# A one-core kernel of mixer, attention and feed-forward layers: half of the first convolution goes from TensorE to VectorE, and parts of the prologue are put in another order

## The chip, the cores and the metric

The kernel runs on one core of a Trainium2 chip. A core has TensorE (PE in the rows, with its weight loads as PEld), VectorE (DVE), ScalarE (ACT), GpSimd (POOL), and SyncE (SP), from which this kernel issues its DMAs. The metric is the device time of one execution in microseconds (us); less is better.

## What is computed

The reference runs four layers on x of 2 x 1024 x 128 in float32, each on a layer norm of x and with a residual: a selective state-space mixer, a feed-forward layer, attention, and the feed-forward layer again. Only the mixer's start matters here:

```python
x = _rmsnorm(hidden_states, norm_w)            # of the layer norm of x
xz = jnp.einsum('bld,de->ble', x, W_in)        # 128 -> 2 * 256
x_in, z = jnp.split(xz, 2, axis=-1)
x_act = _silu(_causal_dwconv(x_in, conv_w))    # 4 taps along the sequence
x_db = jnp.einsum('ble,er->blr', x_act, W_x)   # 64 of dt, 16 of B, 16 of C
delta = jax.nn.softplus(jnp.einsum('blr,re->ble', dt_lr, W_dt) + b_dt)
# scan: h = exp(delta * A) * h + (delta * u) * B;  y = sum over n of h * C
```

## The kernel before

Each sequence is cut in two chunks of 512 positions. The 256 inner channels lie on partitions in two halves, h = 0 and h = 1. A chunk has 16 states. For each state n and half the kernel does this: TensorE spreads row n of B over all partitions with a selection matrix (`b_row`, a bf16 matmul, L1328, all into one PSUM bank), VectorE multiplies it with `du` (`drive`, L959), ScalarE takes exp(delta * A) (`decays`, L659), VectorE scans along the sequence (`scan`, L976), GpSimd multiplies with C (`products`, L506), and TensorE adds the product up in PSUM with an identity matrix (`y_sum`, L1334). B is kept as three bf16 parts that add up to its float32 value, in three groups of rows of the tile `b3`, so that one matmul gives B in float32.

Every engine runs its own program in order and waits on semaphores. The order is written out by hand. The list `ALONE` says what is done for chunk 0 before the first scan. `BESIDE[n]` says what each engine does besides state n; every engine goes through it and does the steps that are its own: "turn" is a transpose on TensorE (L1279), "turned" its copy on ScalarE, "x" two taps of the convolution as float32 matmuls (L1293), "z" the gate's matmul (L1299), "x1" two residual tiles on ScalarE, "silu" the activations of the next chunk with two table loads.

Chunk 0 before the first scan, in the kernel before: the first half of x lands, VectorE takes mean and variance (`moments`), GpSimd the inverse root (`root`, a power, L457), VectorE scales W_in by norm_w (L1096) and makes the four products of W_in and the convolution's taps (`wconv`, L1103), with the first half's `normalise` (L870) between the second and third. The convolution folds the taps into the weights: it is 4 matmuls for each half of the channels. Then come the transposes of chunk 1, the projection `xdb` (L1307), delta (`dt`, L1315), the split of B (`b3_high`, `b3_rest`, `b3_mid`, `b3_low`; L919 to L933), `du` (L941) and the first drives. While it waits for all that, VectorE also does the norm of the second half, the arguments of a sine and cosine (`trig`, L1110 to L1121), the diagonal matrices `diag_d` (L1129) and the coefficients of the feed-forward layer (L1132 to L1137).

## Time and profile before

| | |
|---|---|
| median of 3 runs | 443.07 us (442.58 to 443.31) |
| profiled execution, its time | 444.7 us |
| profiled execution, its span | 442.9 us |
| mean granted TensorE clock | 0.958 |
| busy: PE, DVE, ACT, POOL | 373.3, 379.5, 253.8, 236.8 us |

A row of a timeline gives the start, the length from the start of the first to the end of the last of x so many instructions, engine, line and operation with out<-in, and in brackets the idle time before it and what ended it. A float32 matmul stands in the rows as two passes, so a matmul with 512 columns is x2. A group of the page has the engine's busy time and the mean of one instruction. A row of stretches has, behind the length, each engine's busy time with its count, then the granted TensorE clock as a share of 2.4 GHz, the DMA share and GB/s. Idle time of an engine costs only where the next thing waits for that engine.

### The profile page before, as it was taken

What the parts mean: (1) busy time and instruction counts of PE and PEld (TensorE: products, weight loads), DVE (VectorE), ACT (ScalarE), POOL (GpSimd) and SP (SyncE); (2) the same over time, 40 slices, a digit from 0 to 9 for tenths busy, and PEclk for the clock granted to TensorE, in tenths of its full rate; (3) what the DMA queues carried; (4) which work ended last, traced back from release to release, by engine and by line L of the source; (5) the groups of instructions that cost most, each with busy time, mean ns of one, the idle gap of its engine ahead of it and who ended that gap; (6) DMA issues with size and microseconds to landing.
All of it is one profiled execution on the core that took longest, in us unless ns stands there. A gap on an engine that the chain in (4) does not pass through costs nothing. (4 is left out here: it accounts for less than half of the span.)

```text
span 442.9 us, 4870 instructions
## 1 busy us (share of the span) xinstructions
PE 373.3 (84%) x1408; PEld 213.8 (48%) x1408; DVE 379.5 (86%) x661; ACT 253.8 (57%) x442; POOL 236.8 (53%) x227
## 2 busy tenths in 40 slices
PE   0959979888796897949899879978798999899795
PEld 0414434333442345534355345635566765578664
DVE  5989989989899997699999999999977995456484
ACT  2266589446358475747556635535575775343682
POOL 5808757677468991049877847787931410002000
PEclk9988989999699899799999999999899999899998
DMA  6225422343023224001212260000000000000001
GB/s 193 73 81 162 144 96 101 143 140 97 1 70 126 90 83 120 1 1 48 76 67 67 76 143 1 1 1 0 1 1 0 25 0 15 11 0 2 0 1 48
DMA packets 18027, 25.54 MB, mean 58 GB/s; under 512 B 2192, under 2 KB 7120, under 8 KB 18000
## 3 DMA queue, kind: packets, MB, share of 16 engines
q1 hardware_dynamic: 18000, 25.23, 18.7%
q8 instruction: 11, 0.18, 0.2%
q14 instruction: 16, 0.13, 0.1%
HBM read 23.92 MB, written 1.31 MB: 57 GB/s over the span
## 5 line engine op out<-in xcount | busy, mean ns | idle before, releaser
L506 POOL TENSOR_TENSOR prod<-hs,c_all 128x512 f32<-128x512 f32 x128 | 163.2, 1298 | 65.7 <-DVE hs L976 48.5
L659 ACT ACTIVATE ps<-delta,a_sb 128x512 f32<-128x512 f32 x128 | 87.6, 691 | 73.7 <-DVE hs L976 72.9
L1334 PE MATMUL ps<-prod,ident 128*128 128x512 f32 x256 | 127.2, 617 | 2.3 <-POOL prod L506 1.0
L976 DVE TENSOR_TENSOR_SCAN hs<-ps,state,dbu 128x512 f32<-128x512 f32 x64 | 78.3, 1265 | 1.6 <-DVE dbu L959 0.9
L457 POOL TENSOR_TENSOR rstd<-var_eps,minus_half 128x4 f32<-128x4 f32 (+1 forms) x15 | 16.8, 1123 | 113.0 <-DVE var_eps L841 108.5
L976 DVE TENSOR_TENSOR_SCAN hs<-ps,dbu 128x512 f32<-128x512 f32 x64 | 74.3, 1204 | 2.4 <-issue 2.1
L959 DVE TENSOR_TENSOR dbu<-ps,du 128x512 f32<-128x512 f32 x112 | 72.0, 678 | 4.3 <-PE ps L1328 3.6
L1334 PEld LDWEIGHTS ps<-prod,ident 128*128 128x128 f32 x256 | 49.3, 197 | 53.3 <-issue 36.6
L1328 PE MATMUL ps<-b,bsel 96*128 96x512 bf16 x64 | 25.7, 401 | 36.1 <-DVE dbu L959 34.4
L1404 PEld LDWEIGHTS ps<-w_sb,u 128*128 128x128 f32 x256 | 34.1, 201 | 22.4 <-DVE u L1042 16.5
L1404 PE MATMUL ps<-w_sb,u 128*128 128x128 f32 x256 | 37.1, 291 | 8.3 <-DVE u L1042 8.2
L1387 PE MATMUL ps<-xnT,w_sb 128*128 128x512 f32 x64 | 37.6, 681 | 3.5 <-DVE u L1036 2.6
L1328 PEld LDWEIGHTS ps<-b,bsel 96*128 96x128 bf16 x64 | 6.2, 97 | 58.6 <-DVE dbu L959 52.8
L1455 PEld LDWEIGHTS ps<-ebuf,delta 128*128 128x128 f32 x256 | 31.0, 192 | 7.0 <-issue 6.8
L1036 DVE SCALAR_TENSOR_TENSOR u<-delta,coef,ps 128x512 f32<-128x512 f32 x32 | 23.9, 746 | 10.8 <-ACT delta L690 10.0
L1293 PE MATMUL ps<-xnT,wconv 128*128 128x512 f32 x64 | 32.1, 634 | 0.7 <-ACT xnT L581 0.7
L690 ACT ACTIVATE delta<-s2buf 128x512 f32<-128x512 f32 x32 | 20.1, 630 | 19.8 <-DVE s2buf L1028 19.8
L718 ACT ACTIVATE zs<-ps,negm 128x1024 f32<-128x1024 f32 x16 | 17.9, 1118 | 23.8 <-DVE negm L1076 23.8
L1455 PE MATMUL ps<-ebuf,delta 128*128 128x128 f32 x256 | 31.2, 275 | 0.0
L1435 PE MATMUL ps<-du 128*128 128x512 f32 x64 | 31.0, 610 | 0.0
L681 ACT ACTIVATE sbuf_<-ps,b_turns 128x512 f32<-128x512 f32 x32 | 21.7, 678 | 9.3 <-PE ps L1387 9.3
L1074 DVE TENSOR_REDUCE mx<-ps 128x1 f32<-128x1024 f32 x16 | 19.4, 1212 | 8.3 <-PE ps L1435 8.3
(124 smaller groups left out, 505.9 us busy)
## 6 DMA issues: line engine op xcount, KB each, us to landing
c_all<-bc_scratch SPq DMA_DIRECT2D x32, 512.0 KB, 3.8
b_rows<-bc_scratch SPq DMA_DIRECT2D x4, 1024.0 KB, 8.5
out_dram<-x_tok SPq DMA_DIRECT2D x4, 256.0 KB, 2.3
x_tok<-ttn_a_hidden_states_dram SPq DMA_DIRECT2D x2, 256.0 KB, 3.2
hs<-in_L_attn_a_conv_w_dram SPq DMA_DIRECT2D x1, 512.0 KB, 5.1
x_tok<-ttn_a_hidden_states_dram SPq DMA_DIRECT2D x1, 512.0 KB, 4.0
w_sb<-in_L_ffn_W_dram SPq DMA_DIRECT2D x2, 256.0 KB, 3.8
win_sb<-in_L_attn_a_W_in_dram SPq DMA_DIRECT2D x1, 256.0 KB, 4.3
```

The source lines that it names most:

```text
L506: g.tensor_tensor(prod[:, sl, :], hs[:, sl, :], c_row, ALU.mult).then_inc(prod_ready, 1)
L659: s.activation(ps[:, DA + h, :], delta[:, b, h, c * CH:(c + 1) * CH], ACT.Exp, scale=a_sb[:, h, bass.ds(i * NPT + r, 1)]).then_inc(dA_read ...
L959: v_.tensor_tensor(dbu[:, (2 * r + h) % SLOTS, :], ps[:, BB, :], du[:, b, h, c * CH:(c + 1) * CH], ALU.mult)\
L976: v_.tensor_tensor_scan(hs[:, sl, :], ps[:, DA + h, :], dbu[:, sl, :], initial, ALU.mult, ALU.add)\
L1036: v_.scalar_tensor_tensor(act_sb[:, sl, :], sn[:, sl, :], coef[:, f:f + 1], ps[:, UP[(U - units[0]) % 3], :], ALU.mult, ALU.add)\
L1293: ins = mm(ps[:, bank, :], wconv_v[:, tap, h, :], xnT[:, b, tap + c * CH:tap + (c + 1) * CH], start=(tap == 0), stop=(tap == KCONV - 1))
L1328: mm(ps[:, BB, :], flat(bsel[:, bass.ds(i * NPT + r, 1), :]), b3[:, b, c * CH:(c + 1) * CH], start=True, stop=True).then_inc(B_ready, 1)
L1334: mm(ps[:, YY + h, :], ident[:, :], prod[:, (2 * r + h) % SLOTS, :], start=is0(i) and r == 0, stop=True, skip_group_check=True).then_inc(y ...
L1387: mm(ps[:, UP[(U - first) % 3], :], w1_v[:, U % FC, :], xT_of(b)[:, cols(h)], start=True, stop=True).then_inc(hid_in_psum, 1)
L1404: ins = mm(ps[:, SUM[g_ % 2], i * D:(i + 1) * D], act_sb[:, U % SLOTS, i * P:(i + 1) * P], w2_sb[:, f, :], start=False, stop=(f == FC - 1) ...
L1435: ins = mm(ps[:, bank + t, :], kt, qT(b)[:, t * CH:(t + 1) * CH], start=True, stop=True)
L1455: ins = mm(ps[:, bank, 0:D], pT[:, par, i, :], vt[:, i, :], start=(i == 0), stop=(i == TILES - 1))
```

## The change

1. Half h = 1 of chunk 0 is no longer convolved on TensorE. TensorE makes one product of W_in with the normed x ("x_in", one matmul for four), and VectorE convolves it from PSUM with four operations (`taps_alone`), from a small new load of the taps. ScalarE then takes Silu in place.
2. B's three parts stand at partitions 0, 64 and 96, C at 32. The two lower parts are then one piece of 64 rows: the copy `b3_mid` is one for two, and `b3_rest` works on 64 rows.
3. The selection matrix `bsel` is made from the identity: two adds of 16 columns and one copy to 2048 columns, ahead of GpSimd's first root. Before it was a memset and three selects behind the third root.
4. Chunk 1's transposes ("turn", "turned") move from the prologue into `BESIDE[0]`. The norm of the second half (`norm_rest`) moves behind `taps_alone`, and the wconv products of h = 1 with it. The trig arguments' first five steps stand ahead of the first root's use, with theta loaded second. The coefficients move into `BESIDE[6]`.
5. In state 0 VectorE scans before it makes drive 1. The projection takes h = 1 first.
6. ScalarE copies the first transposes before it does exp of A.

TensorE from its first instruction on, before (xn: the normed x; wconv: weights with a tap; wproj: the projection; b and bsel: B's parts and the selection matrix):

```order
L1279 MATMUL ps<-ident,xn 128x128 [waits xn_ready,win_scaled,consts_made]
L1279 MATMUL ps<-ident,xn 128x128 x3
L1293 MATMUL ps<-xnT,wconv 128x512 [waits wconv_ready,side_copied]
L1293 MATMUL ps<-xnT,wconv 128x512 [waits wconv_ready] x3
L1293 MATMUL ps<-xnT,wconv 128x512 x4
L1279 MATMUL ps<-ident,xn 128x128 [waits side_copied,xn_ready]
L1279 MATMUL ps<-ident,xn 128x128 x3
L1307 MATMUL ps<-u,wproj 128x512 [waits side_copied,wproj_ready]
L1307 MATMUL ps<-u,wproj 128x512
L1315 MATMUL ps<-xdb,wdt_sb 128x512 [waits side_copied,mamba_w_loaded]
L1315 MATMUL ps<-xdb,wdt_sb 128x512 [waits side_copied]
L1328 MATMUL ps<-b,bsel 128x512 [waits b3_ready,diag_ready,consts_made]
```

TensorE, now:

```order
L1328 MATMUL ps<-ident,xn 128x128 [waits xn_ready,win_scaled,consts_made]
L1328 MATMUL ps<-ident,xn 128x128 x3
L1335 MATMUL ps<-xnT,win_sb 128x512 [waits side_copied]
L1349 MATMUL ps<-xnT,wconv 128x512 [waits wconv_ready,side_copied]
L1349 MATMUL ps<-xnT,wconv 128x512 [waits wconv_ready] x3
L1366 MATMUL ps<-u,wproj 128x512 [waits side_copied,wproj_ready]
L1366 MATMUL ps<-u,wproj 128x512 [waits side_copied]
L1374 MATMUL ps<-xdb,wdt_sb 128x512 [waits side_copied,mamba_w_loaded]
L1374 MATMUL ps<-xdb,wdt_sb 128x512 [waits side_copied]
L1387 MATMUL ps<-b,bsel 128x512 [waits b3_ready,diag_ready,consts_made]
L1387 MATMUL ps<-b,bsel 128x512 [waits dbu_ready] x2
L1328 MATMUL ps<-ident,xn 128x128 [waits side_copied,xn_ready]
```

Four of the convolution's eight matmuls are gone and one with win_sb (L1335) has come. The transposes of chunk 1 stood ahead of the projection (the second L1279); now they stand behind the third b_row (the last row). What follows them on TensorE now:

```order
L1328 MATMUL ps<-ident,xn 128x128 x3
L1355 MATMUL ps<-xnT,win_sb 128x512 [waits side_copied] x2
L1387 MATMUL ps<-b,bsel 128x512 [waits dbu_ready]
L1393 MATMUL ps<-prod,ident 128x512 [waits prod_ready] x2
L1349 MATMUL ps<-xnT,wconv 128x512 [waits side_copied]
```

Behind them stand the two z matmuls (L1355), and only then the b_row of state 3 (the next L1387).

ScalarE from the prologue's sine to state 1, before (ps<-delta,a_sb is `decays`, x_tok the residual tiles):

```order
L738 ACTIVATE trig<-trig 128x8 [waits trig_args]
L577 ACTIVATE u<-ps 128x512 [waits side_filled] x2
L581 COPY xnT<-ps 128x512 [waits side_filled]
L565 ACT_TABLE_LOAD
L581 COPY xdb<-ps 128x512 [waits side_filled]
L579 ACTIVATE delta<-ps,bdt_sb 128x512 [waits side_filled] x2
L562 ACT_TABLE_LOAD
L659 ACTIVATE ps<-delta,a_sb 128x512 [waits du_ready,a_ready]
L659 ACTIVATE ps<-delta,a_sb 128x512
L642 ACTIVATE x_tok<-x_tok,minus_mean_rstd,one_rstd 128x128 [waits xn_ready,x1_scales]
L642 ACTIVATE x_tok<-x_tok,minus_mean_rstd,one_rstd 128x128
L659 ACTIVATE ps<-delta,a_sb 128x512 [waits h_ready]
```

ScalarE, the same place now:

```order
L616 ACTIVATE u<-u 128x512 [waits convolved_alone]
L590 ACTIVATE u<-ps 128x512 [waits side_filled]
L578 ACT_TABLE_LOAD
L594 COPY xdb<-ps 128x512 [waits side_filled]
L592 ACTIVATE delta<-ps,bdt_sb 128x512 [waits side_filled] x2
L575 ACT_TABLE_LOAD
L675 ACTIVATE ps<-delta,a_sb 128x512 [waits du_ready,a_ready]
L675 ACTIVATE ps<-delta,a_sb 128x512
L594 COPY xnT<-ps 128x512 [waits side_filled]
L658 ACTIVATE x_tok<-x_tok,minus_mean_rstd,one_rstd 128x128 [waits xn_ready,x1_scales]
L658 ACTIVATE x_tok<-x_tok,minus_mean_rstd,one_rstd 128x128
L675 ACTIVATE ps<-delta,a_sb 128x512 [waits h_ready]
```

The copy of chunk 1's transposes (xnT) has gone from ahead of the softplus table to behind the decays of state 0, and the decays of state 1 (the last row) stand behind it.

The diff, without declarations, renames and lines that only move:

```diff
 ALONE = (
-    convolved(0, 0) + [("x_out", 0, 0)] + convolved(0, 1) + [("x_out", 0, 1), ("turn", 1), ("turned", 1), ("softplus_tables", 0)]
-    + [("xdb", 0), ("xdb_out", 0), ("dt", 0, 0), ("dt", 0, 1), ("softplus", 0)]
+    [("x_in", 0)] + convolved(0, 0) + [("taps", 0), ("x_out", 0, 1), ("x_out", 0, 0), ("softplus_tables", 0)]
+    + [("norm_rest", 0), ("xdb", 0), ("xdb_out", 0), ("dt", 0, 0), ("dt", 0, 1), ("softplus", 0)]
...
 BESIDE = [
-    [("z", 0, 0), ("z", 0, 1), ("x1", 0, 0)],
+    [("turn", 1), ("turned", 1), ("z", 0, 0), ("z", 0, 1), ("x1", 0, 0)],
...
-    outs("z", 1) + [("silu", 1), ("norm", 1, 4), ("root", 4)],
+    outs("z", 1) + [("silu", 1), ("norm", 1, 4), ("root", 4), ("coef", 0)],
...
+            sp.dma_start(theta[:, :], phases.rearrange("(p c) -> p c", c=FC)).then_inc(theta_loaded, 16)
             sp.dma_start(normw_sb[:, :], norm_w.rearrange("(p o) -> p o", o=1)).then_inc(win_loaded, 16)
...
+            pool.wait_ge(consts_made, 1)
+            g.tensor_tensor(sel[:, :], selected(B_ROWS[0]), selected(B_ROWS[1]), ALU.add).then_inc(sel_made, 1)
+            pool.wait_ge(sel_made, 1)
+            g.tensor_tensor(sel[:, :], sel[:, :], selected(B_ROWS[2]), ALU.add).then_inc(sel_made, 1)
+            pool.wait_ge(sel_made, 2)
+            g.tensor_copy(bsel[:, :, :], sel[:, :].unsqueeze(2).to_broadcast([P, NST, P])).then_inc(consts_made, 1)
...
-            chain.link(g.memset(bsel[:, :, :], 0.0))
-            for part in range(3):
-                ins = g.affine_select(out=bsel[:, :, :], in_=bsel[:, :, :], compare_op=ALU.not_equal, fill=1.0,
-                                      base=-32 * part, pattern=[[-1, NST], [0, P]], channel_multiplier=1)
...
+                    if (name, k, h) == ("x_out", 0, 1):
+                        act.wait_ge(convolved_alone, KCONV)
+                        s.activation(u[:, b, h, cols(k)], u[:, b, h, cols(k)], ACT.Silu).then_inc(side_copied, 1)
...
-                    v_.tensor_copy(b3[32:64, b, cols(k)], b3_rest[32:64, :]).then_inc(b3_mid_ready, 1)
-                    v_.tensor_copy(b3_mid[64:96, :], b3_rest[64:96, :]).then_inc(b3_mid_ready, 1)
+                    v_.tensor_copy(b3[B_ROWS[1]:, b, cols(k)], b3_rest[B_ROWS[1]:, :]).then_inc(b3_mid_ready, 1)
...
             def scan_state(q, i, r):
+                first = (q, i, r) == (0, 0, 0)
+                if first:
+                    scan(q, i, r)
                 if not (isinstance(i, int) and i * NPT + r == NST - 1):
                     drive(q, i + (r + 1) // NPT, (r + 1) % NPT)
...
+            def taps_alone():
+                dve.wait_ge(taps_loaded, 16)
+                dve.wait_ge(side_filled, DONE["x1", 0])
+                src, dst = ps[:, BANK[FIRST["x1", 0]], :], u[:, 0, 1, 0:CH]
+                v_.tensor_scalar(dst, src, taps[:, 1, KCONV - 1:KCONV], None, ALU.mult).then_inc(convolved_alone, 1)
+                for d in range(1, KCONV):
+                    dve.wait_ge(convolved_alone, d)
+                    v_.scalar_tensor_tensor(dst[:, d:], src[:, :CH - d], taps[:, 1, KCONV - 1 - d:KCONV - d], dst[:, d:],
+                                            ALU.mult, ALU.add).then_inc(convolved_alone, 1)
+            def norm_rest():
+                dve.wait_ge(x_rest_loaded, 16)
+                moments(0, HT, TILES)
+                twice_normed(HT, TILES)
+                normed_once()
+                scaled_taps(1)
+                root_known(1)
+                normalise(0, xn, rstd2, HT, TILES, xn_ready, HT)
+                step("norm", 0, 5)
...
+                elif name == "x_in":
+                    pe.wait_ge(side_copied, DONE["turn", k])
+                    mm(ps[:, side_bank(("x1", k), 0), :], win_v[:, 0, 1, :], xT_of(b)[:, cols(k)], start=True, stop=True)\
+                        .then_inc(side_filled, 1)
```

## Rows read from the trace of the kernel before

**Rows 1.** Stretch of the states of chunk 0: length, PE, PEld, DVE, ACT, POOL, clock, DMA.
```profile
28.00:92.00 64.00, 55.96 (x132) 24.36 (x133) 60.78 (x90) 44.13 (x90) 44.41 (x34) 0.92 0.41 133
```

**Rows 2.** Timeline of VectorE, from the first norm to drive 4.
```profile
4.84 0.17 DVE L846 TENSOR_SCALAR var_eps<-mv 128x4 f32<-128x4 f32 x1
6.04 0.49 DVE L1096 TENSOR_SCALAR win_sb<-win_sb,normw_sb 128x512 f32<-128x512 f32 x1 [1.03 <-DMA win_sb<-in_L_attn_a_W_in_dram]
...
8.45 1.11 DVE L870 TENSOR_SCALAR xn<-x_tok,mv,rstd 128x128 f32<-128x128 f32 x4
...
10.55 0.86 DVE L856 BATCH_NORM_STATS2 stats<-x_tok 128x6 f32<-128x128 f32 x4
...
14.94 1.67 DVE L897 TENSOR_SCALAR one_rstd<-rstd 128x8 f32<-128x8 f32 x1
...
24.41 0.42 DVE L919 CAST b<-xdb 96x512 bf16<-96x512 f32 x1 [1.03 <-ACT xdb L581]
...
27.21 1.29 DVE L941 TENSOR_TENSOR du<-delta,u 128x512 f32<-128x512 f32 x2
...
30.46 1.29 DVE L959 TENSOR_TENSOR dbu<-ps,du 128x512 f32<-128x512 f32 x2 [0.64 <-PE ps L1328]
...
42.85 1.27 DVE L959 TENSOR_TENSOR dbu<-ps,du 128x512 f32<-128x512 f32 x2
```

**Rows 3.** Timeline of TensorE, from its first instruction to the sixth state.
```profile
9.71 1.09 PE L1279 MATMUL ps<-ident,xn 128*128 128x128 f32 x4 [9.71 <-DVE xn L870]
11.46 9.54 PE L1293 MATMUL ps<-xnT,wconv 128*128 128x512 f32 x16 [0.67 <-ACT xnT L581]
...
32.21 3.62 PE L1299 MATMUL ps<-xnT,win_sb 128*128 128x512 f32 x4
...
54.49 1.88 PE L1299 MATMUL ps<-xnT,win_sb 128*128 128x512 f32 x4
...
61.23 0.61 PE L1328 MATMUL ps<-b,bsel 96*128 96x512 bf16 x1 [2.92 <-DVE dbu L959]
```

**Rows 4.** Stretches: the convolution's first part, and the z matmuls.
```profile
11.46:16.50 5.04, 5.04 (x6) 2.17 (x7) 4.73 (x23) 0.21 (x1) 4.38 (x3) 1.00 0.53 153
32.20:35.60 3.40, 3.40 (x5) 1.10 (x4) 3.40 (x5) 2.09 (x5) 2.49 (x2) 0.50 0.98 175
```

**Rows 5.** Timeline of ScalarE, from the second Silu to the first residual tiles.
```profile
22.13 1.28 ACT L565 ACT_TABLE_LOAD   x1
23.73 0.58 ACT L581 COPY xdb<-ps 128x512 f32<-128x512 f32 x1 [0.31 <-PE ps L1307]
...
26.41 0.69 ACT L579 ACTIVATE delta<-ps,bdt_sb 128x512 f32<-128x512 f32 x1 [0.17 <-PE ps L1315]
...
29.84 0.86 ACT L642 ACTIVATE x_tok<-x_tok,minus_mean_rstd,one_rstd 128x128 f32<-128x128 f32 x2
```

**Rows 6.** Groups of VectorE by shape: line, operation, count, busy, mean.
```profile
L1036 DVE SCALAR_TENSOR_TENSOR u<-delta,coef,ps 128x512 f32<-128x512 f32 x32 | 23.9, 746 | 10.8 <-ACT delta L690 10.0 <-DVE x_tok L1048 0.5 <-issue 0.4
...
L1222 DVE COPY delta<-ps 128x512 f32<-128x512 f32 x8 | 5.5, 689 | 6.4 <-PE ps L1446 6.4
...
L1103 DVE TENSOR_TENSOR wconv<-win_sb,hs 128x256 f32<-128x256 f32 x4 | 2.3, 618 | 0.8 <-DMA hs<-in_L_attn_a_conv_w_dram 0.8
```

**Rows 7.** Timeline of GpSimd in the prologue.
```profile
5.09 1.03 POOL L457 TENSOR_TENSOR rstd<-var_eps,minus_half 128x4 f32<-128x4 f32 x1 [3.01 <-DVE var_eps L846]
...
14.68 1.84 POOL L485 MEMSET bsel<- 96x2048 bf16 x1
```

**Rows 8.** Groups of GpSimd by shape.
```profile
L469 POOL TENSOR_SCALAR xn<-x_tok,rstd,shift 128x128 f32<-128x128 f32 x28 | 13.6, 501 | 0.7
...
L457 POOL TENSOR_TENSOR rstd<-var_ln,minus_half 128x8 f32<-128x8 f32 x2 | 3.3, 1672 | 0.0
```

**Rows 9.** Timeline of VectorE and of ScalarE around state 7.
```profile
63.25 2.34 DVE L976 TENSOR_TENSOR_SCAN hs<-ps,dbu 128x512 f32<-128x512 f32 x2 [2.08 <-issue]
...
62.47 0.69 ACT L659 ACTIVATE ps<-delta,a_sb 128x512 f32<-128x512 f32 x1
```

More of the change, by code:

```diff
@@ L29 @@
 TPC = CH // P
-B3 = 96
+B_ROWS, C_ROWS, LOW_ROWS = (0, 64, 96), 32, 96
 SLOTS = 4
@@ L133, in side_use @@
         return [(name, k, 1)]
+    if name == "x_in":
+        return [("x1", k, 1)]
     if name in ("z", "dt") or name == "x" and step[3] == 0:
@@ L484, in _ @@
             root(2)
-            chain.link(g.memset(bsel[:, :, :], 0.0))
-            for part in range(3):
-                ins = g.affine_select(out=bsel[:, :, :], in_=bsel[:, :, :], compare_op=ALU.not_equal, fill=1.0,
-                                      base=-32 * part, pattern=[[-1, NST], [0, P]], channel_multiplier=1)
-                if part < 2:
-                    chain.link(ins)
-            ins.then_inc(consts_made, 1)
             def products(q, i, r):
@@ L730, in _ @@
             exp_tables()
+            for st in TURN_FIRST:
+                step(*st)
             act.wait_ge(small_w_loaded, 16 * N_SMALL)
@@ L733, in _ @@
             silu_sin_tables()
-            for st in TURN_FIRST:
-                step(*st)
             act.wait_ge(trig_args, 1)
@@ L908, in step @@
                     norm_step(k, *args)
+                elif name == "taps":
+                    taps_alone()
+                elif name == "norm_rest":
+                    norm_rest()
+                elif name == "coef":
+                    coefficients()
                 elif name == "half_norm":
@@ L988, in scan_state @@
                     gate(q - 1)
-                scan(q, i, r)
+                if not first:
+                    scan(q, i, r)
             def gate(q):
```

110 lines of the change are left out of this document (61 added, 49 removed).

## The prediction, made before the changed kernel ran

> **What bounds the kernel now.** I read the stretches first, then the timelines of the engines up to the seventh state, engine by engine. In the states of the first sequence VectorE is busy for 60.78 of 64 us and TensorE for 55.96 [rows 1]; the little that VectorE idles there is in a few places that are named below. The stages before and behind it hang together: nothing after the first loads waits for a fixed moment, so what the prologue loses or gains is passed on, unless a wait further on takes it up. So the sum is made in the prologue, from the moment x has landed, up to state 7.
>
> The prologue before is one chain. Variance (4.84), root (ends 6.12) [rows 7], the scaling of W_in at 6.04, two wconv products ahead of the norm at 8.45 [rows 2], transposes at 9.71, convolution 11.46 to 21.0 [rows 3], softplus table and the copy of xdb, which ends at 24.31, the second softplus, which ends at 27.10 [rows 5], du at 27.21, second drive 30.46 to 31.75 [rows 2]. Behind it come the states. The forecast compares that last point, the end of drive 1, with the same point after.
>
> **The change up to the end of drive 1.** The working is in us from the start of the span.
>
> *Start.* VectorE puts five small trig steps between variance and norm. Each is like the 0.17 of the variance step, some 0.2 with its link: 5.01 + 1.0 = 6.0, hidden behind the root, which ends at 6.12. They need theta, now the second load. Then the norm, 1.11, ends at 7.3, and the scaling of W_in, 0.49 [rows 2], at 7.8. TensorE waits for both: transposes at 7.95 in place of 9.71. The two products and the wait for the convolution's weights, which stood ahead of the norm, are off the path. They are made now from 7.8 to about 9.0: four with 128 columns, at half of 0.618 [rows 6], before TensorE asks for them.
>
> *GpSimd ahead of the root.* GpSimd was idle for 3.01 before 5.09, so it was free at 2.08 [rows 7]. Two small adds take it to about 2.7; then comes a copy of 2048 columns, which no row shows. From below it is bounded by the memset of 2048 columns, 1.84 [rows 7]. From above I take the dearest one-input row, 501 ns for 128 columns [rows 8], by which 2048 would take 8.0. I take 2.0, near the memset, since it too handles 2048 columns in one instruction. It then ends at 4.7, before the root at 5.09: no cost, and also none to gain. By the upper bound it ends at 10.7, and the start is 5.6 later.
>
> The page "GPSIMD Engine Reference" of the Trainium skill (§ Elementwise — side-by-side cycle accounting) puts a body of up to two operations at 1.03 cycles per element; at the 1.2 GHz in that page's table an estimate for this copy is 1.8 us, and the sum would be the same.
>
> *TensorE.* The transposes take 1.09 and are copied at 9.05 to 9.65. The convolution's first six passes took 5.04, 0.84 each [rows 4], the later ones 0.43 (the 9.54 of 16 passes [rows 3] less 5.04, over ten, is 0.45 with the tail). The column grants the full clock there, but a pass took twice what it took later. TensorE starts 1.76 earlier now, so I let the slow passes end 1.7 earlier, at 14.8. Now there are ten passes: two for x_in, 9.7 to 11.4; eight for h = 0, of which four are slow, to 14.8, and four fast, to 16.5. Silu of h = 0 ends at 17.3. TensorE has done the projection's h = 1 part by then, and its h = 0 part ends at 18.2. ScalarE's table load (1.28 [rows 5]) ends at 18.6, so the copy of xdb ends at 19.2, against 24.31: 5.1 earlier.
>
> *VectorE's convolution.* It starts at 11.6, when x_in has left TensorE. One operation from PSUM is 0.69, and three with PSUM and SBUF are 0.75 each [rows 6], plus three links of 0.04: 14.7. Silu by 15.4, before the projection can take it at 16.5. It is hidden with 1.1 to spare.
>
> *norm_rest on VectorE,* from 14.7: moments 0.86 [rows 2] and 0.7 for the rest, to 16.3; four wconv products, 1.2, to 17.5; norm 1.1, to 18.6; then it waits for GpSimd's second root there, which starts at 17.3 and takes 1.67 [rows 8], to 19.0; two scales and two diagonals, to 19.7. xdb is there at 19.2, so this row of work is 0.5 late: the cover is used up.
>
> *B's parts and du.* Before, from 24.41 to 27.21 [rows 2], 2.80. One copy of 0.45 (0.42 [rows 2] and its link) goes: 2.35, to 22.05. The second softplus ends 2.79 behind the copy of xdb [rows 5], at 22.0, so du is not held. Du 1.29 and drive 0 1.29 end at 24.7. Scan 0 is now next, and takes 2.3; drive 1 ends at 28.2. Before it ended at 31.75 [rows 2]: 3.55 earlier, with scan 0, which came after it before, already done. The 0.64 that VectorE idled before drive 1 [rows 2] is not saved. It moves to between drive 1 and drive 2, since all b_rows use one bank.
>
> **The states behind it.** Here the change adds a wait. TensorE now has, behind the third b_row (28.2), chunk 1's transposes (1.09, at the low clock: 0.50 was granted in the z matmuls [rows 4]), then z (3.6 [rows 3]), then the b_row of state 3. ScalarE is in order too: it waits for the transposes (29.7), copies them (0.58), does two residual tiles (0.86 [rows 5]), and only then the decays of state 1, at 31.2. VectorE could have begun scan 1 at 30.2. It begins at 31.9 and, with the second decay behind it, ends at 34.3. The gate's copies then hold the decays of state 2, for another 0.7. Against drive 1's end, the distance to drive 4 loses one scan (2.3) and gains the 0.64 idle, the late scan 1 (1.7 and 0.4 for its second decay) and the 0.7: before 42.85 - 31.75 = 11.1 [rows 2]; now 12.25. So 1.15 of the 3.55 is given back, and 2.4 is left; the bounds of this term are 0 (rival C) and twice 1.15 (rival B). TensorE itself has room: its b_row of state 5 waits for that drive.
>
> *The coefficients* are six steps of 0.2, 1.2 in all, now in front of drive 8. There VectorE idles 2.08 before the scan at 63.25, since ScalarE is in its Silu block until 62.47 [rows 9]. Their cover is that block; without it they cost 1.2. So nothing.
>
> *TensorE behind them.* It idled 2.92 there and came back at the low clock [rows 3]; now it idles 1.2 longer, as drive 8 is later against the rest. What follows on it is y_sum and the projection of chunk 1; if the low clock lasts 1 to 2 us longer, 0.5 to 1 us of that work is late, with ScalarE's later decays behind it. Bounds 0 and 0.9, taken 0.4.
>
> *The other edits.* For chunks 1 to 3 ScalarE has one cast less of 0.6, next to decays that have room. Taps is a tenth small load; the others are issued 0.5 later, and the last of them is needed later than it lands. Nothing.
>
> Sum: 3.55 - 1.15 - 0.4 = 2.0. Own span 442.9 - 2.0 = 440.9; with the 1.8 around it, 442.7 against 444.7. The median shown is 1.6 under that execution, so 443.07 - 2.0 = 441.1.
>
> **The rivals.**
> *A. GpSimd's copy is slow (the slower side).* In front of the first root, each us beyond 2.3 delays root, norm and TensorE by one. At 4.3 (2.1 ns a column) the gain of 2.0 is gone; the decisive point for slower by 0.9 is 5.2, 2.5 ns a column. Against it: the memset's 0.9. For it: the 3.9 a column of [rows 8], with which the time is 443.07 - 2.0 + 5.6 = 446.7. The same copy could also hold VectorE: the row at 14.94 took 1.67 for 8 columns while GpSimd's memset ran [rows 2, 7]. The page "GPSIMD Engine Reference" (§ Key points) says the two engines contend when VectorE is in a two-port mode or has two SBUF inputs; by that rule, the trace agrees, and the variance step at 4.84 would be held too, by as much as the copy runs past it.
> *B. The gain is taken up in the states.* The low clock lasts longer behind 28.2, the holds of ScalarE repeat in states 2 to 5, and the projection of chunk 1 comes later. Twice the holds, 2.3, and 0.9 for TensorE leave 0.35: 442.7. For it: ScalarE's list is in order, and 0.50 was granted right there. Against it: behind state 2 VectorE has the statistics of eight tiles (twice the 0.86 [rows 2] and more), in which both others catch up.
> *C. The holds do not show.* If the clock is high when the transposes come, or the scan of state 1 is covered otherwise, the 3.55 stays, and with norm_rest in time, 0.5 more: 4.0, so 439.0.
> *D. The edit does not do what it says:* VectorE's convolution comes later than 16.5. It would need 1.8 more in four operations; half its price would be passed on. I give that to B.
>
> **How the numbers follow.** Forecast 0.67 (its own range 440.2 to 442.0), A slow enough to matter 0.09, B 0.14, C 0.10. This kernel's measurements tell about 0.2%, 0.9 us, from nothing. Faster: the forecast and C, and a little of B and mild A, 0.82. Within 0.2%: most of B, a part of A, 0.12. Slower: the rest of A, 0.06. The range goes from 439.4, most of C, to 442.9, most of B.
>
> **What would show it.** Transposes at 8.0, x_in to 11.4, last convolution pass at 16.5, copy of xdb ending at 19.2, drive 1 at 28.2. ScalarE's copy of chunk 1's transposes right behind decays 0 and a wait of VectorE for ScalarE before scan 1 of about 1.7. The coefficients inside the wait before scan 7. GpSimd's copy at about 2.0. It is wrong if that copy runs beyond 2.3, if the first scans come earlier by 3.5 and state 7 by less than 1, or if the gain at state 7 is not the gain at the end.

## The result, and the profile after

The changed kernel takes 438.27 us (median of 4 runs, 438.11 to 438.32) against 443.19 us for the kernel before on the same chip (442.58 to 444.8). The ratio is 0.9876, 95% interval 0.9841 to 0.991. Two later series of the same two kernels gave 0.9908 [0.9885, 0.9931] and 0.9912 [0.9877, 0.9947]; in the three series the medians lie 4.9, 4.0 and 4.6 us apart. So the change gives 4 to 5 us, where 2.0 were forecast, and 438.27 lies under the range that was given (439.4 to 442.9).

The head of the page of the changed kernel, with busy time by engine:

```profile
span 436.3 us, 4862 instructions
...
PE 367.6 (84%) x1402; PEld 210.6 (48%) x1402; DVE 376.8 (86%) x668; ACT 251.1 (58%) x439; POOL 229.8 (53%) x226
```

VectorE has 2.7 us less work than before and TensorE 5.7, GpSimd 7.0. The span went from 442.9 to 436.3. The busy totals don't tell why: the start does. The timeline of GpSimd, up to the first root:

```profile
2.03 0.22 POOL L466 TENSOR_TENSOR sel<-ident 128x16 f32<-128x16 f32 x1
2.33 0.22 POOL L468 TENSOR_TENSOR sel<-sel,ident 128x16 f32<-128x16 f32 x1
2.61 1.89 POOL L470 CAST bsel<-sel 128x2048 bf16<-128x2048 f32 x1
5.02 1.03 POOL L480 TENSOR_TENSOR rstd<-var_eps,minus_half 128x4 f32<-128x4 f32 x1 [0.52 <-DVE var_eps L861]
```

The unknown of the forecast, the copy of 2048 columns, takes 1.89. It ends 0.52 before the root can begin, which starts at 5.02 for 5.09 in [rows 7].

TensorE's timeline, from its first instruction to the first products of the states. It answers to [rows 3]:

```profile
7.78 1.09 PE L1328 MATMUL ps<-ident,xn 128*128 128x128 f32 x4 [7.78 <-DVE win_sb L1131]
9.54 2.07 PE L1335 MATMUL ps<-xnT,win_sb 128*128 128x512 f32 x2 [0.67 <-ACT xnT L594]
11.41 5.62 PE L1349 MATMUL ps<-xnT,wconv 128*128 128x512 f32 x8
16.87 1.98 PE L1366 MATMUL ps<-u,wproj 128*128 128x512 f32 x4
...
28.14 0.61 PE L1387 MATMUL ps<-b,bsel 128*128 128x512 bf16 x1 [3.04 <-DVE dbu L981]
28.54 1.06 PE L1328 MATMUL ps<-ident,xn 128*128 128x128 f32 x4
29.40 3.45 PE L1355 MATMUL ps<-xnT,win_sb 128*128 128x512 f32 x4
...
59.34 0.39 PE L1387 MATMUL ps<-b,bsel 128*128 128x512 bf16 x1 [4.33 <-DVE dbu L981]
59.56 3.32 PE L1393 MATMUL ps<-prod,ident 128*128 128x512 f32 x4
```

The convolution's sixteen passes are ten (x2 and x8), and the projection starts at 16.87 for 21.73. At 28.54 and 29.40 are the moved transposes and z at the low clock.

VectorE's timeline, the rows that answer to [rows 2] and [rows 9]:

```profile
6.17 1.12 DVE L885 TENSOR_SCALAR xn<-x_tok,mv,rstd 128x128 f32<-128x128 f32 x4 [0.34 <-POOL rstd L480]
...
11.72 0.75 DVE L1155 TENSOR_SCALAR u<-ps,taps 128x512 f32<-128x512 f32 x1 [1.59 <-PE ps L1335]
12.51 2.32 DVE L1158 SCALAR_TENSOR_TENSOR u<-ps,taps,u 128x511 f32<-128x511 f32 x3
...
19.68 0.43 DVE L940 CAST b<-xdb 128x512 bf16<-128x512 f32 x1
...
22.04 1.29 DVE L963 TENSOR_TENSOR du<-delta,u 128x512 f32<-128x512 f32 x2
23.37 1.29 DVE L981 TENSOR_TENSOR dbu<-ps,du 128x512 f32<-128x512 f32 x2
24.58 2.33 DVE L998 TENSOR_TENSOR_SCAN hs<-ps,dbu 128x512 f32<-128x512 f32 x2
26.82 1.26 DVE L981 TENSOR_TENSOR dbu<-ps,du 128x512 f32<-128x512 f32 x2
28.79 1.29 DVE L981 TENSOR_TENSOR dbu<-ps,du 128x512 f32<-128x512 f32 x2 [0.70 <-PE ps L1387]
31.68 2.34 DVE L998 TENSOR_TENSOR_SCAN hs<-ps,dbu 128x512 f32<-128x512 f32 x2 [1.60 <-ACT ps L675]
33.94 0.66 DVE L981 TENSOR_TENSOR dbu<-ps,du 128x512 f32<-128x512 f32 x1
35.02 2.34 DVE L998 TENSOR_TENSOR_SCAN hs<-ps,dbu 128x512 f32<-128x512 f32 x2 [0.42 <-ACT ps L675]
...
39.60 0.17 DVE L861 TENSOR_SCALAR var_eps<-mv 128x8 f32<-128x8 f32 x1
...
39.75 1.28 DVE L981 TENSOR_TENSOR dbu<-ps,du 128x512 f32<-128x512 f32 x2
...
59.96 2.34 DVE L998 TENSOR_TENSOR_SCAN hs<-ps,dbu 128x512 f32<-128x512 f32 x2 [0.68 <-DVE dbu L981]
```

Drive 1 ends at 28.08 (26.82 + 1.26), where it ended at 31.75: 3.67. The 1.60 behind "ACT" before the scan at 31.68 is the added wait.

**Where the gain is.** One pair of traces misleads here, so both kernels were profiled twice more. The means of three profiles each, in us (scans counted from 0, sixteen to a chunk):

| moment | before | after | gain |
|---|---|---|---|
| drive 1 ends | 31.79 | 28.19 | 3.60 |
| drive 4 starts | 43.27 | 39.98 | 3.29 |
| scan 7 | 63.54 | 60.25 | 3.29 |
| scan 10 | 75.66 | 73.47 | 2.19 |
| scan 20 (the fifth of the next chunk) | 117.81 | 115.63 | 2.18 |
| scan 21 | 122.88 | 119.93 | 2.95 |
| scan 32 (the first of the second sequence) | 199.25 | 196.00 | 3.25 |
| scan 36 | 212.63 | 209.10 | 3.53 |
| ScalarE's last table load | 411.01 | 406.92 | 4.09 |
| span | 442.13 | 437.12 | 5.01 |

The gain is made by 32 us, a third of it is lost behind scan 7, and it comes back and grows in steps. Behind scan 7 the change alters only the split of B in chunks 1 to 3 (one cast for two, the same parts on other rows). From scan 36 to scan 62, over two of these chunks, the gain stays at 3.53 to 3.55, so nothing of it is seen there.

### The profile page after: what moved, and what is told of

Same layout as the page of the kernel before. It is cut to its first block and busy times, and to the rows that moved or that the text cites. A ratio compares the mean times of both kernels' runs of the same rounds, so it can differ in the third digit from the quotient of the medians.

```text
span 436.3 us, 4862 instructions
## 1 busy us (share of the span) xinstructions
PE 367.6 (84%) x1402; PEld 210.6 (48%) x1402; DVE 376.8 (86%) x668; ACT 251.1 (58%) x439; POOL 229.8 (53%) x226
## 3 DMA queue, kind: packets, MB, share of 16 engines
q1 hardware_dynamic: 18144, 25.23, 19.2%
## 5 line engine op out<-in xcount | busy, mean ns | idle before, releaser
L1387 PE MATMUL ps<-b,bsel 128*128 128x512 bf16 x64 | 25.2, 394 | 36.9 <-DVE dbu L981 35.4
L1463 PEld LDWEIGHTS ps<-w_sb,u 128*128 128x128 f32 x256 | 32.3, 192 | 22.6 <-DVE u L1068 16.8
L1463 PE MATMUL ps<-w_sb,u 128*128 128x128 f32 x256 | 35.2, 281 | 8.5 <-DVE u L1068 8.3
L1446 PE MATMUL ps<-xnT,w_sb 128*128 128x512 f32 x64 | 37.5, 680 | 3.8 <-DVE u L1062 2.6
L1387 PEld LDWEIGHTS ps<-b,bsel 128*128 128x128 bf16 x64 | 6.3, 99 | 58.2 <-DVE dbu L981 52.4
L706 ACT ACTIVATE delta<-s2buf 128x512 f32<-128x512 f32 x32 | 20.2, 630 | 19.7 <-DVE s2buf L1054 19.7
L1494 PE MATMUL ps<-du 128*128 128x512 f32 x64 | 29.9, 592 | 0.0
L1349 PE MATMUL ps<-xnT,wconv 128*128 128x512 f32 x56 | 28.2, 631 | 0.0
L1054 DVE SCALAR_TENSOR_TENSOR s2buf<-s2buf,sbuf_ 128x512 f32<-128x512 f32 x32 | 23.3, 727 | 3.3 <-ACT s2buf L702 3.3
```

The source lines that it names most:

```text
L1054: v_.scalar_tensor_tensor(part[:, sl, :], whole[:, sl, :], ROUND, turn[:, sl, :], ALU.subtract, ALU.subtract)\
L1387: mm(ps[:, BB, :], flat(bsel[:, bass.ds(i * NPT + r, 1), :]), b3[:, b, c * CH:(c + 1) * CH], start=True, stop=True).then_inc(B_ready, 1)
L1446: mm(ps[:, UP[(U - first) % 3], :], w1_v[:, U % FC, :], xT_of(b)[:, cols(h)], start=True, stop=True).then_inc(hid_in_psum, 1)
L1463: ins = mm(ps[:, SUM[g_ % 2], i * D:(i + 1) * D], act_sb[:, U % SLOTS, i * P:(i + 1) * P], w2_sb[:, f, :], start=False, stop=(f == FC - 1) ...
L1494: ins = mm(ps[:, bank + t, :], kt, qT(b)[:, t * CH:(t + 1) * CH], start=True, stop=True)
```

## The experiments

The interval behind a ratio is 95%, and each ratio is to the kernel before on the same chip.

**1. The same two kernels again.** No edit.

> The kernel before, profiled a second time. Its first profile ended 442.9 us after the start, and was 1.6 us above the median; against it the changed kernel gains 2.2 us by chunk 0's end, 3.2 by 121 us, 3.6 by 186 us, 5.3 by 386 us and 6.6 at the end. Theory K (TensorE's clock: the later steps of the gain come from places where TensorE resumes at the low clock in one execution and not in the other) expects the same schedule up to drive 4 (42.85 us within 0.1), but one or more of the steps at 121, 186, 386 and 434 us gone or changed, and a span nearer 441.3. Theory W (less work: fewer casts and another layout of B's parts shorten the later chunks) expects the same times within 0.2 at all of these marks apart from one common shift.

> The changed kernel, profiled a second time. Both theories: 438.3 within 0.3, drive 4 at 39.75, drive 8's scan at 59.96. Theory K expects the low clock of TensorE at about the same places (28 to 32, 60 to 64, 111 to 115, 141 to 144, 176, 197, 313 us), since four runs of it lay within 0.2 us; theory W says nothing of the clock.

before_again 443.5 us, ratio 0.9996 [0.9975, 1.0018]; after_again 439.27, ratio 0.9908 [0.9885, 0.9931]. The gain is confirmed, nearer to 4 than to 5; for the changed kernel 438.3 within 0.3 was expected, and 439.27 came. The traces show that the profile which the forecast read (span 442.9) was a long execution; this one has 441.8. They also differ from each other inside: drive 4 is at 43.61, where both theories expected 42.85, and from scan 7 to scan 10 it is 11.72 in one trace of the kernel before and 12.91 in the other. So two executions of one kernel are not one common shift apart, as theory W had it; they differ by steps at single places, as theory K had it.

**2. Work put in front of du on VectorE.** Does what the prologue loses reach the end?

```diff
+                    for j in range(1):                     # late_3: range(3)
+                        v_.tensor_tensor(pad[:, j, :], u[:, 0, 1, 0:CH // 2], u[:, 0, 1, CH // 2:CH], ALU.mult)
```

> The changed kernel with one more VectorE multiplication of 256 columns (about 0.42 us, result unused) right ahead of du of chunk 0: all that follows is shifted. Theory W: the end moves by the same 0.4 us. Theory K: drive 4 moves by 0.4, but the end by another amount, by -1 to +2 us, and a comparison of the two traces shows the step at a place where TensorE resumes after an idle time at another clock.

> The changed kernel with three such multiplications (about 1.2 us) ahead of du of chunk 0. Theory W: the end moves by 1.2 us, three times late_1. Theory K: drive 4 by 1.2, the end by an amount that is not three times that of late_1, with steps of 0.5 to 1.7 us at resumptions of TensorE.

late_1 440.14, ratio 0.9927 [0.9906, 0.9948]; late_3 439.77, 0.9923 [0.9896, 0.9949]. Late_3's scan 7 is at 60.93, 0.77 behind late_1's 60.16, as three operations for one should give, but at scan 10 it is 0.78 ahead (73.47 for 74.25), and the medians are the same within their intervals. So a delay of 0.77 is passed on through the states up to scan 7 and is not seen at the end. That the end moves three times as far with three operations, as theory W had it, did not come; at 440.14 and 439.77 both are 0.5 to 0.9 above the later medians of the changed kernel (439.27 and 439.23).

**3. The copy of chunk 1's transposes one state later on ScalarE.**

```diff
-    [("turn", 1), ("turned", 1), ("z", 0, 0), ("z", 0, 1), ("x1", 0, 0)],
-    outs("z", 0) + [("x", 1, 0, 0), ("x1", 0, 2)],
+    [("turn", 1), ("z", 0, 0), ("z", 0, 1), ("x1", 0, 0)],
+    [("turned", 1)] + outs("z", 0) + [("x", 1, 0, 0), ("x1", 0, 2)],
```

> The changed kernel with ScalarE's copy of chunk 1's transposes moved from ahead of state 1's decays to behind them. My theory of the hold: scan 1 then starts right after drive 2 (30.1 in place of 31.7 us), scan 2 is not held for ScalarE either, and drive 4 comes at 38.1 to 39.0 in place of 39.75, unless the b_row of state 3, which is behind the z matmuls until 33.0, holds drive 3 (then 0.4 to 0.8 of the 1.6 shows). Rival: TensorE is the one that decides (its row of matmuls from 28.1 to 56 is unbroken), so drive 4 and the scan of state 7 move by less than 0.3. At the end the same amount within 1 us, for the clock.

439.15, ratio 0.9898 [0.9874, 0.9922]. VectorE's timeline of this kernel:

```profile
30.05 2.33 DVE L998 TENSOR_TENSOR_SCAN hs<-ps,dbu 128x512 f32<-128x512 f32 x2
33.59 0.69 DVE L981 TENSOR_TENSOR dbu<-ps,du 128x512 f32<-128x512 f32 x1 [1.22 <-PE ps L1387]
35.25 2.34 DVE L998 TENSOR_TENSOR_SCAN hs<-ps,dbu 128x512 f32<-128x512 f32 x2 [0.96 <-ACT ps L675]
```

Scan 1 is 1.6 earlier and its wait is gone, but then drive 3 waits 1.22 for its b_row, which stands behind the slow z on TensorE, and scan 2 waits 0.96. Drive 4 is at 39.98, as in the changed kernel's mean. The wait of 1.60 is shown, but it is one of two that lie side by side: without the one, the other ends last. The expected 38.1 to 39.0 for drive 4 did not come; the rival, that TensorE decides, held.

**4. GpSimd's copy twice.**

```diff
+            g.tensor_copy(bsel[:, :, :], sel[:, :].unsqueeze(2).to_broadcast([P, NST, P])).then_inc(sel_made, 1)
+            pool.wait_ge(sel_made, 3)
```

> The changed kernel with GpSimd's copy to 2048 columns done twice (1.89 us more), ahead of the first root. It ended 0.52 us before the root was asked for. If GpSimd there is on the path as rival A had it: root, norm, transposes and all that follows are 1.4 later, a little more if the copy also holds VectorE's variance step (up to 1.6), and the end by 1.4 within 1 us. Rival: VectorE's steps of theta and the loads of W_in hide a part, and it is under 1.0 at drive 4.

439.92, ratio 0.9917 [0.9896, 0.9937]. TensorE starts at 9.34 (7.78), drive 1 starts at 28.37 (26.82), scan 7 at 61.68 (59.96). GpSimd's timeline, and the variance step of VectorE's:

```profile
2.62 1.89 POOL L470 CAST bsel<-sel 128x2048 bf16<-128x2048 f32 x1
4.58 1.90 POOL L472 CAST bsel<-sel 128x2048 bf16<-128x2048 f32 x1
6.58 1.04 POOL L482 TENSOR_TENSOR rstd<-var_eps,minus_half 128x4 f32<-128x4 f32 x1
```

```profile
4.63 1.87 DVE L863 TENSOR_SCALAR var_eps<-mv 128x4 f32<-128x4 f32 x1
```

The root comes 1.56 later than in the changed kernel (6.58 for 5.02): the second copy takes 1.97 with its link, and 0.4 of it falls into the wait of 0.52. VectorE's variance step is held too, as rival A said: it takes 1.87 where it takes 0.17 in the changed kernel, and ends at 6.50, just behind the second copy (6.48). The root comes behind both, so this run does not part the two. The mechanism of rival A is right and its price was wrong only: a copy that outlasts the slack delays the start of the states by as much. At the end the median is 0.7 above the later medians of the changed kernel, not 1.6, and the profiled span (438.6) is 1.5 above their mean of three.

**5. The coefficients in the prologue, or in the middle of chunk 0,** in place of in front of drive 8.

```diff
-    outs("z", 1) + [("silu", 1), ("norm", 1, 4), ("root", 4), ("coef", 0)],
+    outs("z", 1) + [("silu", 1), ("norm", 1, 4), ("root", 4)],
...
+                coefficients()          # in norm_rest; coef_mid: ahead of state 7 in scan_state
```

> The changed kernel with the six coefficient steps back in the prologue, behind the diagonals, ahead of B's parts. Theory: they are 1.2 us in the open there, as VectorE is late for xdb already, so drive 1 is 1.2 later; at state 7 nothing is given back by the scan, since that waited for ScalarE, but TensorE resumes 1.2 earlier after its idle time there. End 0 to 1.2 later, with my point at 0.6. Rival: they cost nothing at either place (late-loaded weights and ScalarE hide them), 0.

> The changed kernel with the six coefficient steps between drive 8 and the scan of state 7, in the same idle time of VectorE, but behind what TensorE waits for. My term on TensorE: it then idles 3.1 us there in place of 4.3, and y_sum and the projection of chunk 1 behind it come up to 1.2 us earlier; the softplus table of chunk 1 at 67 to 68.5 us in place of 68.0 and 69.0, the end 0.3 to 1.2 earlier. Rival: the length of the low clock there is set by the execution and not by the idle time; then the mean of the runs moves by less than 0.3.

coef_prologue 439.31, ratio 0.9908 [0.9889, 0.9928]; coef_mid 439.3, 0.9915 [0.9897, 0.9933]: both as the changed kernel. In the prologue they delay drive 1 and scan 7 by 1.2 against the changed kernel's first profile, and yet no median shows a loss (0.6 was expected). TensorE's timeline of coef_prologue tells why:

```profile
59.41 0.39 PE L1388 MATMUL ps<-b,bsel 128*128 128x512 bf16 x1 [3.14 <-DVE dbu L981]
59.63 1.88 PE L1394 MATMUL ps<-prod,ident 128*128 128x512 f32 x4
```

With the six steps gone from in front of drive 8 TensorE idles 3.14, not 4.33, and comes back at the full clock: y_sum takes 1.88 where it takes 3.32 in the changed kernel. The granted clock is 1.00 from 59.0 to 62.5 there, and 0.50 from 61.0 to 62.5 in the changed kernel. Scan 10 comes at 73.05 (73.47 in the changed kernel's mean), although scan 7 was a microsecond later. In coef_mid it comes at 72.23, 1.24 earlier than that mean. So the coefficients are not free in front of drive 8; they are hidden on VectorE and cost on TensorE, up to scan 10. That this reaches the end is not shown: coef_mid was expected 0.3 to 1.2 earlier, and its median and span (436.9 for 437.1) are the changed kernel's.

**6. Drive 1 ahead of scan 0, as before.**

```diff
-                first = (q, i, r) == (0, 0, 0)
+                first = False
```

> The changed kernel with state 0 in the old order, drive 1 ahead of scan 0. The 0.7 us idle then stands between drive 0 and drive 1 again and TensorE gets chunk 1's transposes 2.3 us earlier. My theory of the hold: ScalarE copies the transposes during scan 0, so that scan 1 is not held for ScalarE (1.6 us less idle) and drive 4 comes 0.5 to 1.5 us earlier than 39.75. Rival: the order in the change is the better one, by the idle time it hides, and drive 4 comes 0 to 0.7 later.

438.3, ratio 0.9892 [0.9862, 0.9922]. Scan 1 is at 30.16 (31.68), drive 4 at 38.40 (39.75), scan 7 at 58.61 (59.96); the 1.35 at drive 4 lies in the expected 0.5 to 1.5. The third b_row comes earlier, and with it transposes, z and ScalarE's copy, and the wait before scan 1 falls from 1.60 to 0.17. Putting the scan first, a part of the change, costs 1.35 in the states; the median is 0.9 under the later ones of the changed kernel, which the intervals do not part.

**7. The same, and the residual tiles later on ScalarE; then that and the coefficients in the middle.**

```diff
-    [("turn", 1), ("turned", 1), ("z", 0, 0), ("z", 0, 1), ("x1", 0, 0)],
-    outs("z", 0) + [("x", 1, 0, 0), ("x1", 0, 2)],
-    [("x", 1, 0, 1), ("norm", 1, 0), ("root", 3), ("x1", 0, 4)],
-    [("x_out", 1, 0), ("x", 1, 1, 0)],
-    [("x", 1, 1, 1), ("x1", 0, 6)],
+    [("turn", 1), ("turned", 1), ("z", 0, 0), ("z", 0, 1)],
+    outs("z", 0) + [("x", 1, 0, 0)],
+    [("x", 1, 0, 1), ("norm", 1, 0), ("root", 3), ("x1", 0, 0)],
+    [("x_out", 1, 0), ("x", 1, 1, 0), ("x1", 0, 2)],
+    [("x", 1, 1, 1), ("x1", 0, 4), ("x1", 0, 6)],
```

> The order of state 0 as before (drive 1 ahead of scan 0), and the residual tiles of ScalarE moved out of BESIDE[0] and [1] to [2] to [4]. With drive 1 first alone, drive 4 came at 38.40, with scan 1 0.25 and scan 2 0.65 late. Theory that ScalarE's list holds them: scan 1 and 2 start right behind their drives, drive 4 at 37.5 to 37.8, the end 0.6 to 0.9 earlier than with drive 1 first alone (438.3). Rival: TensorE's row of matmuls up to 53 decides, and state 7 moves by less than 0.3.

> Drive 1 first, the residual tiles later, and the coefficients behind drive 8: the three together. If each is worth what its own theory says, 1.5 + 0.5 + 0.6 less than the changed kernel: 436 to 437.5 us. If TensorE's row decides, 437.8 to 438.6.

> The kernel before, profiled a third time, for the places where TensorE resumes at the low clock. Theory K: the marks behind state 7 differ from both earlier profiles by up to 2 us, and the step of about 1.2 us behind 410 us (28.6 us from there to the end in both, against 27.4 in all profiles of the changed kernel) is there or not by chance. Rival S: that step is a fixed property of the kernel before, and is there a third time.

x1_late 437.67, ratio 0.9877 [0.9843, 0.9911]; all_three 436.65, 0.9854 [0.9827, 0.9882]; before_third 443.25, 0.9997 [0.9978, 1.0017]. x1_late has scan 2 a microsecond earlier than drive_first (32.67 for 33.67) and drive 4 only 0.26 earlier (38.14, where 37.5 to 37.8 was expected); scan 7 moves by 0.27, so the rival, TensorE's row, held. All_three is the fastest kernel, inside its expected 436 to 437.5. Before_third settles the step behind 410 us in part: from ScalarE's last table load to the end it is 31.49, 31.30 and 30.58 in the three profiles of the kernel before. Most of the step comes and goes (theory K), and 0.4 of it is there each time (rival S).

**8. TensorE convolves both halves again; the rest of the change stays.**

```diff
-    [("x_in", 0)] + convolved(0, 0) + [("taps", 0), ("x_out", 0, 1), ("x_out", 0, 0), ("softplus_tables", 0)]
+    convolved(0, 0) + [("x_out", 0, 0)] + convolved(0, 1) + [("x_out", 0, 1), ("softplus_tables", 0)]
```

> The changed kernel, but TensorE convolves both halves of chunk 0 again (four matmuls for h = 1 in place of x_in), with its products made beside those of h = 0; the norm of the second half stays behind, and everything else stays. The prologue's sum: six slow passes as before (0.84) end about 1.7 earlier than in the kernel before, so at 14.8, ten fast ones to 19.1; the copy of xdb ends at 22.0 (19.56 in the changed kernel) and drive 1 at 30.5 (28.1). If the gain of the changed kernel is passed on from the prologue, this one loses 2.4 of it: 441.7, ratio about 0.997 to the kernel before. If the gain comes mainly from the other edits or from the layout behind state 7, it stays under 440.3 (ratio under 0.994).

441.9 (12 runs), ratio 0.9974 [0.9948, 1.0], where 441.7 and 0.997 were expected. Its convolution and projection on TensorE:

```profile
9.56 8.82 PE L1349 MATMUL ps<-xnT,wconv 128*128 128x512 f32 x16 [0.68 <-ACT xnT L594]
19.16 1.96 PE L1366 MATMUL ps<-u,wproj 128*128 128x512 f32 x4 [0.78 <-ACT u L590]
```

Drive 1 ends at 30.17, scan 7 is at 61.94. So of the 3.3 to 3.6 at these two places, 1.6 come from the other edits, which move the start (TensorE's first instruction is at 9.62 and 7.89 in the means), and 1.7 to 2.0 from the convolution. In the medians of this series the convolution's part is larger, 2.7, and 1.9 come from the rest; by the ratio the rest is 1.2 (0.26% of 443.8), and its interval touches zero.

**9. The changed kernel and the fastest one, once more.**

> The changed kernel once more. Its ratio has been 0.9876 and 0.9908. By the theory that the difference between these is where TensorE comes back at 1.2 GHz in the single execution, the ratio falls between 0.987 and 0.992 again and the profile's distance to the profiles of before differs by up to 2 us from mark to mark. By the forecast (2.0 us) it would be 0.9955.

> drive first in state 0, residual tiles later and the coefficients in the middle of chunk 0, all together, once more, on the same chip as the changed kernel. If its lead over the changed kernel is real, it is 1.5 to 3.5 us faster than it here too (ratio to the kernel before 0.983 to 0.988); if it was the luck of where TensorE came back fast, both come within 1 us.

after_third 439.23, ratio 0.9912 [0.9877, 0.9947], as expected; all_three_again 436.55, ratio 0.9859 [0.9825, 0.9893]. On one chip all_three is 2.7 us faster than the changed kernel; its lead is real: each of its six runs (435.48 to 437.73) is under each of the changed kernel's six (438.36 to 439.37). It beats both kernels: 1.4% under the kernel before.

## Why the prediction missed the size

The direction was right, and so was the sum up to drive 1. The forecast size was half of the measured one. The step that failed is the end of the sum: behind scan 7 it has one term, a loss of 0.4, and puts all that follows at nothing. There the gain goes from 3.29 down to 2.19 at scan 10 and up to 5.01 at the end. Two terms of the sum were mis-sized as well: the give-back, 0.31 for 1.15, and TensorE behind the coefficients, 1.10 for 0.4. These two errors cancel, and the 2.19 at scan 10, near the forecast 2.0, is luck. The prediction's own sign of being wrong, that the gain at state 7 is not the gain at the end, is met. Step by step:

**The prologue: right in its sum.** Forecast and profile: transposes 7.95 and 7.78; x_in to 11.4 and 11.41; last convolution pass 16.5 and 17.03 (the projection, which begins behind it, was forecast for 16.5 and starts at 16.87); VectorE's convolution 11.6 to 14.7 and 11.72 to 14.83; copy of xdb to 19.2 and 19.56; VectorE free for B at 19.7 and 19.68; du 22.05 and 22.04; end of drive 1 28.2 and 28.08, mean of three 28.19. The slow passes of the convolution ended later than taken, by 0.5, and VectorE's row of norm_rest covered it, since it was the later of the two; that this miss cost nothing is luck. GpSimd's copy, forecast 2.0, took 1.89. The page "GPSIMD Engine Reference" of the Trainium skill (§ Elementwise — side-by-side cycle accounting), from which 1.8 was estimated, was near.

**The give-back in the first states: over-sized.** Forecast 1.15, measured 0.57 in the first pair of traces (drive 1's end to drive 4: 11.10 before, 11.67 after) and 0.31 in the means. The wait before scan 1 was forecast well: scan 1 at 31.9, and it stands at 31.68. Two smaller terms were wrong. The 0.4 for the second decay of state 1 did not come: that decay ends at 32.29, inside the first half of the scan, and the row at 31.68 is 2.34 for two scans, with no gap. ScalarE's row:

```profile
31.60 0.69 ACT L675 ACTIVATE ps<-delta,a_sb 128x512 f32<-128x512 f32 x1
```

And the hold of state 2 was 0.42 to 0.59, not 0.7.

The third part is one that the trace read for the forecast could not show. In VectorE's timeline the two other executions of the kernel before have a step of eight columns that lasts 0.8 us, where it was 0.27 in the first and is 0.17 in all three of the changed kernel. From before_again, VectorE and then GpSimd:

```profile
42.81 0.82 DVE L846 TENSOR_SCALAR var_eps<-mv 128x8 f32<-128x8 f32 x1
```

```profile
39.71 1.27 POOL L511 TENSOR_TENSOR dbu<-b_rows,du 128x512 f32<-128x512 f32 x1 [0.60 <-DMA b_rows<-bc_scratch]
41.09 2.50 POOL L506 TENSOR_TENSOR prod<-hs,c_all 128x512 f32<-128x512 f32 x2
```

GpSimd's product ends at 43.59, the small step at 43.63. It is held until GpSimd is done. GpSimd is late by a DMA there (0.60), which came in time in the first execution. In the changed kernel GpSimd's product ends at 39.16 and the step begins at 39.60. The page "GPSIMD Engine Reference" of the Trainium skill (§ Key points) says that the engines contend when VectorE is in a two-port mode or has two SBUF inputs. The trace agrees as far as it goes, 0.82 for 0.17; it does not show the mode. The forecast used such a hold for rival A alone, and not on the states. There it was worth 0.5 of the mean gain, and 0.4 of that was not in the profile that the forecast read.

**The coefficients and TensorE behind them: right in place, wrong in size both ways.** The coefficients stand at 56.81 to 57.95 inside ScalarE's block, as said. TensorE's idle time rose from 2.92 to 4.33 (1.2 more were forecast; 1.4 came in this pair, 1.2 in the means), and it came back at the low clock. The forecast took 0.4 and at most 0.9; the means lose 1.10 between scan 7 and scan 10, and part of that is the single execution: one of the three profiles of the kernel before takes 12.91 there as well, for 12.83 to 13.43 in the changed kernel. The loss was then taken to last until the end, and that step failed: 0.77 come back at scan 21.

**That the rest passes on what it is given: wrong.** "What the prologue loses or gains is passed on, unless a wait further on takes it up" holds up to scan 7 (3.60, 3.29, 3.29). Further on there are waits that take up or give. TensorE's timeline ahead of scan 21, of the kernel before:

```profile
113.71 0.61 PE L1328 MATMUL ps<-b,bsel 96*128 96x512 bf16 x1 [4.34 <-DVE dbu L959]
114.11 1.92 PE L1340 MATMUL ps<-u,diag_d 128*128 128x512 f32 x2
115.82 3.33 PE L1334 MATMUL ps<-prod,ident 128*128 128x512 f32 x4
...
120.77 0.38 PE L1328 MATMUL ps<-b,bsel 96*128 96x512 bf16 x1
```

and of the changed kernel:

```profile
111.54 0.61 PE L1387 MATMUL ps<-b,bsel 128*128 128x512 bf16 x1 [4.35 <-DVE dbu L981]
111.94 1.91 PE L1399 MATMUL ps<-u,diag_d 128*128 128x512 f32 x2
113.65 2.29 PE L1393 MATMUL ps<-prod,ident 128*128 128x512 f32 x4
...
117.56 0.38 PE L1387 MATMUL ps<-b,bsel 128*128 128x512 bf16 x1
```

The work and the idle time are the same. What differs is where within y_sum the clock rises: 3.33 against 2.29. The b_row behind it is late by that, and VectorE waits for it, before and after:

```profile
121.19 1.29 DVE L959 TENSOR_TENSOR dbu<-ps,du 128x512 f32<-128x512 f32 x2 [1.63 <-PE ps L1328]
```

```profile
117.98 1.29 DVE L981 TENSOR_TENSOR dbu<-ps,du 128x512 f32<-128x512 f32 x2 [0.58 <-PE ps L1387]
```

The three profiles of the kernel before wait 1.63, 0.85 and 1.76 there, those of the changed kernel 0.58, 0.62 and 0.73, late_1 0.85, late_3 and tensor_conv 1.89. So a kernel's own executions differ here, and the changed kernel's were the shorter ones in three of three.

**The tail, and what stays open.** The same kind of row stands at the end. In the first profile of the kernel before the last sixteen matmuls of the feed-forward layer start at 435.76 behind a wait for VectorE, and take 3.65 in one row. In the changed kernel the last sixteen stand in two rows, from 430.08 to 432.81, which is 2.73 with an idle time of 0.41:

```profile
435.76 3.65 PE L1404 MATMUL ps<-w_sb,u 128*128 128x128 f32 x16 [0.89 <-DVE u L1042]
```

```profile
430.08 1.16 PE L1463 MATMUL ps<-w_sb,u 128*128 128x128 f32 x8 [0.89 <-DVE u L1068]
431.65 1.16 PE L1463 MATMUL ps<-w_sb,u 128*128 128x128 f32 x8 [0.41 <-DVE u L1068]
```

The two other profiles of the kernel before have two rows there too. A smaller wait is in all three of them, on VectorE ahead of the same instruction, and in none of the fourteen profiles of the changed kernel and its variants. Before and after:

```profile
431.90 0.75 DVE L1036 SCALAR_TENSOR_TENSOR u<-delta,coef,ps 128x512 f32<-128x512 f32 x1 [0.47 <-DVE x_tok L1048]
```

```profile
426.23 0.75 DVE L1062 SCALAR_TENSOR_TENSOR u<-delta,coef,ps 128x512 f32<-128x512 f32 x1
```

It is worth 0.37: from ScalarE's last table load to the end it is 30.2 in all fourteen, and 30.58 in the best of the three. Both programs do the same there, and why one waits is open.

Of the 5.01 between the mean spans, the 3.29 at scan 7 are shown, place by place, as what the change does (with the 0.5 of the step of eight columns in them, which hangs on a DMA). The other 1.7 come behind it:

- Up to scan 32 the loss of 1.10 is made good (3.25).
- Of the 1.8 behind scan 32, 0.4 is the wait just shown.
- Some 1.4 are stalls that a single profile of the kernel before has and its two others have not: 0.8 ahead of scan 34 in the third, 1.9 between the last scan and the last table load in the first, and in the last 25 us 0.9 in the first and 0.7 in the second. Each is worth a third of itself in the mean. The 1.9 stands in the profiles of x1_late and tensor_conv too, so a kernel with the change can have it. These 1.4 are luck of six profiles.

But the medians of the three series also lie 4.0 to 4.9 apart, 0.7 to 1.6 above the 3.29. How much of that is the 0.4, and whether the changed kernel meets TensorE's clock better by its place in time, no run here settles. Tensor_conv, 1.6 ahead at scan 7, had 0.4 left at scan 32 and in the span, so that can also go the other way.

**The base.** The profile that the forecast was read from has a span 1.1 to 1.2 over the two others of the same kernel. The medians of that kernel (443.07 to 443.82) hide single runs of 440.72 to 445.82. The prediction's 0.9 us for telling a difference from nothing was about right for a median, and too little for one trace.

**The rivals.** A fell (copy 1.89, no slow side). B fell: the holds of ScalarE do not repeat beyond state 2, and 0.31 is given back where it had 2.3. C was the nearest: its 439.0 was within 0.3 of the later medians, but not by its reason, as the holds did show. D fell: VectorE's convolution, with Silu at 15.49, was ready 1.4 before TensorE took it at 16.87.

## What to carry to other kernels

Work that moves from TensorE to an engine which waits for it anyway shortens the start until another engine's row of work becomes the later one: here the projection comes 2.3 earlier by it (19.16 to 16.87) and drive 1 2.0. Where the path up to the first repeated stage is one chain, as here, such a sum can come out within 0.2 us from a profile. What the shift is worth at the end did not: profile both kernels more than once and compare at marks, because a stall that another execution doesn't have (the 0.82 of a step of eight columns, the 1.63 before a drive) is taken for the property of a kernel otherwise. Small work that is hidden on its own engine can still cost on the engine that waits for it, here 1.2 us more idle time and a return at the low clock: place it where the next engine is fed. Its worth at the end is not shown by itself; all_three, which has it with two other moves, is the fastest kernel.
